# A delta-rule scan re-laid with heads and key channels on partitions, its sums done by matmuls

### What is the reference?

```python
x = x + _L0_attn_a_ref(_layernorm(x), ...)     # delta rule
x = x + _L0_ffn_ref(_layernorm(x), ...)        # 16 experts, top 4, and a shared one
x = x + _L0_attn_b_ref(_layernorm(x), ...)     # causal attention
x = x + _L0_ffn_ref(_layernorm(x), ...)
...
def _step(Sm, inputs):                         # Sm: [batch 16, head 16, d 16, e 16]
    q_t, k_t, v_t, beta_t = inputs
    Sk = jnp.einsum('bhde,bhe->bhd', Sm, k_t)
    delta = v_t - Sk
    Sm = Sm + beta_t[..., None] * jnp.einsum('bhd,bhe->bhde', delta, k_t)
    o_t = jnp.einsum('bhde,bhe->bhd', Sm, q_t)
    return (Sm, o_t)
```

### What does the change do?

The state is turned: partitions now hold 8 heads x 16 key channels e, two halves a of heads lie along the free axis, and each half has 16 value channels d x 16 batches b, that is 256 columns. A sum over e is a sum over 16 partitions: a matmul with a 128 x 128 matrix of blocks of ones (`headsum`) adds it and spreads it over the same 16 partitions at once. The value vector is spread by ScalarE into `vx` (v at the partition of its own d, negated, zero elsewhere) and put into the same PSUM bank by a first matmul of the accumulation (`place`); the second adds S*k, and VectorE takes the result times k off the state. The products with q go to `pq`, and every four tokens 16 matmuls of 128 columns collect the outputs. A token is thus eight VectorE instructions of 256 columns, four matmuls of 256 columns and, on average, four of 128; ScalarE has four instructions of 128 columns more. The two small reductions and the subtraction are gone.

The scan has eight segments of 64 tokens with double buffers for k, v and q, so loading no longer stands between segments: the transposes of a segment are part of its projection, which runs beside the segment before. Two units of 512 rows leave each segment; the outputs come out with channels on partitions, so the transposes and copies ahead of the output projection are gone. The FFN groups are 4, 4, 4, 2, 2, 2, ... units instead of 4, 4, 4, 1, 3, 2, ...; the first attention batch waits for the group of the last two units.

```diff
-GROUPS = [4, 4, 4, 1, 3, 2, 4, 4, 4, 2]
+GROUPS = [4, 4, 4, 2, 2, 2, 4, 4, 4, 2]
+SEG = 64
...
-    misc = Slots([4, 5, 7, 0, 1, 2, 3])
+    misc = Slots([4, 5, 7, 2, 3])
...
+    for t in range(SEQ):
+        if t % SEG == 0:
+            ahead = Strand(project(t // SEG + 1) if t // SEG + 1 < NS else iter(()))
+        expand(t)
+        put("step", t, 0)
+        others()
+        put("step", t, 1)
+        gather(t)
+        if t % SEG == 4 and t >= SEG:
+            turned.add(t // SEG - 1)
+        others()
+        put("step", t, 2)
+        others()
...
-            while 48 + b not in added_up or (b >= 6 and b + 6 not in scattered):
+            while 56 + b // 2 not in added_up or (b >= 6 and b + 6 not in scattered):
...
+        def place(pe, t):
+            pe.wait_ge(s["d_rec"], 48)
+            pe.wait_ge(s["vx"], CH * (t // CH) + CH)
+            for a in range(2):
+                if t:
+                    pe.wait_ge(s["scan"], scan_at(t) - 3 + a)
+                o = e.matmul(U[a], headsum, vx[t // CH % 2][:, t % CH, a, :, :].rearrange("p d b -> p (d b)"), start=True,
+                             stop=False, skip_group_check=True)
+            o.then_inc(s["vm1"], 1)
...
+            elif name == "step":                       # TensorE
+                t, third = u
+                if third == 0:
+                    for a in range(2):
+                        pe.wait_ge(s["scan"], scan_at(t) + 1 + a)
+                        o = e.matmul(U[a], headsum,
+                                     tk[:, a, :, :].rearrange("p d b -> p (d b)"), start=False, stop=True,
+                                     skip_group_check=True)
+                        o.then_inc(s["sk"], 1)
+                elif third == 2 and t + 1 < SEQ:
+                    place(pe, t + 1)
+            elif name == "o_sum":
+                c, lo, hi = u
+                pe.wait_ge(s["scan"], scan_at(CH * c + CH) + (4 if c + 1 < NCH else 2))
+                pe.wait_ge(s["od"], c)
+                for d in range(lo, hi):
+                    o = e.matmul(psum[:, 1, 0:128], pick[:, 15 - d:143 - d],
+                                 pq[c % 2][:, :, :, d, :].rearrange("p t a b -> p (t a) b"), start=(d == 0),
+                                 stop=(d == 15), skip_group_check=True)
+                o.then_inc(s["os"], 1)
...
             elif name == "step":                       # VectorE
-                    e.tensor_tensor(tk[:, :, :, :], S[:, :, :, :], ktt, ALU.mult).then_inc(s["scan"], 1)
...
-                    e.tensor_reduce(skb[:, :, :], tk[:, :, :, :], AX.X, ALU.add).then_inc(s["scan"], 1)
...
+                    for a in range(2):
+                        dv.wait_ge(s["scan"], max(c - 1 + a, 1))
+                        e.tensor_tensor(tk[:, a, :, :], S[:, a, :, :], bc(ks[q % 2][:, i, a, :], 1, 16),
+                                        ALU.mult).then_inc(s["scan"], 1)
                     if t:
+                        outputs(dv, t - 1)
                 elif third == 1:
+                    for a in range(2):
+                        dv.wait_ge(s["sk"], 2 * t + 1 + a)
+                        e.tensor_tensor(to[:, a, :, :], U[a].rearrange("p (d b) -> p d b", d=16),
+                                        bc(ks[q % 2][:, i, a, :], 1, 16), ALU.mult).then_inc(s["scan"], 1)
                 else:
+                    for a in range(2):
+                        dv.wait_ge(s["scan"], c + 3 + lag + a)
+                        e.tensor_tensor(S[:, a, :, :], S[:, a, :, :], to[:, a, :, :], ALU.subtract).then_inc(s["scan"], 1)
...
+            elif name == "v_spread":                   # ScalarE
+                for d in range(4 * r, 4 * r + 4):
+                    o = e.activation(vx[c % 2][:, :, :, d, :], src, ACT.Identity, scale=own_d[:, d:d + 1])
```

More of the change, by code:

```diff
@@ L176, in stages @@
     pblk, pT = Slots([0]), Slots([0])
+    rows_put = set()
     def project(q):
[L179 to L184, removed]
-                yield LIGHT
[L186 to L211, removed]
@@ new lines, in chunk @@
+        def chunk(n):
+            bi, bf = yield from pblk.take()
+            nth[f"px{bi}"] += 32
+            ready = (f"px{bi}", nth[f"px{bi}"])
+            put("p_in", n, bi, bf)
+            yield LIGHT
+            xi, xt = yield from normed(("block", bi), ready, 2, pT)
+            pblk.give(bi, "xt", xt)
+            for m in (2 * n, 2 * n + 1):
+                mi, mf = yield from misc.take()
+                put("p_kq", m, xi, xt, mi, mf)
+                yield LIGHT
+                put("p_q_out", m, mi)
+                yield LIGHT
+                put("p_k_out", m, mi)
+                misc.give(mi, "pke", m + 1)
+                mi, mf = yield from misc.take()
+                put("p_v", m, xi, xt, mi, mf)
+                yield LIGHT
+                put("p_v_out", m, mi)
+                misc.give(mi, "pve", m + 1)
+            pT.give(xi, "pvm", 2 * n + 2)
+            put("p_square", n)
@@ L212, in project, with turned_in @@
             yield LIGHT
-            for i in range(4):
+            put("p_sum", n)
+            while q >= 2 and q - 2 not in rows_put:
                 yield LIGHT
-                put("p_sum", k, i)
+            yield from turned_in("q", n)
+        def turned_in(slot, n):
+            mi, mf = yield from misc.take()
+            put("p_turn", slot, n, mi, mf)
             yield LIGHT
-            put("p_root", k)
+            put("p_load", slot, n, mi)
+            misc.give(mi, "l" + slot, n + 1)
@@ L218, in project @@
+        chunks = [chunk(4 * q + i) for i in range(4)]
+        if q:
+            for c in chunks:
+                yield from c
+        else:
+            yield from staggered(chunks, 3)
+        put("p_beta", q)
+        yield LIGHT
+        put("p_root", q)
+        yield LIGHT
+        put("p_norm", q)
+        yield LIGHT
+        for i in range(4):
+            put("p_scale", 4 * q + i, 1)
+            put("p_scale", 4 * q + i, 0)
             yield LIGHT
-            put("p_norm", k)
+            yield from turned_in("v", 4 * q + i)
@@ L220, in project, with first_rows @@
             yield LIGHT
-            for i in range(8):
-                yield LIGHT
-                put("p_scale", k, i)
+            yield from turned_in("k", 4 * q + i)
             yield LIGHT
     added = {}
-    def first_rows(q, n):
+    def first_rows(u):
         for j in range(4):
+            m = 4 * u + j
             oi, of = yield from xo.take()
-            nth[f"xo{oi}"] += 16
+            nth[f"xo{oi}"] += 32
             v = nth[f"xo{oi}"]
-            put("o_in", q, n, j, oi, of)
+            put("o_in", m, oi, of)
+            yield LIGHT
@@ L234, in first_rows @@
             mi, mf = yield from misc.take()
[L235 to L243, removed]
             nth["ow"] += 1
             ow = nth["ow"]
-            put("o_proj", oc, mi, ci)
-            otc.give(ci, "ow", ow)
+            put("o_proj", m, mi, mf)
@@ L248, in first_rows @@
             yield LIGHT
             nth["oadd"] += 1
-            put("o_add", ow, n, j, mi, oi, v)
+            put("o_add", ow, u, j, mi, oi, v)
             misc.give(mi, "oadd", nth["oadd"])
             xo.give(oi, "oadd", nth["oadd"])
-            added[4 * q + n] = nth["oadd"]
+            added[u] = nth["oadd"]
             yield LIGHT
+        if u % 2:
+            rows_put.add(u // 2)
     def attention(b, norm):
@@ L605, in stages @@
     pT.free = [f for f in pT.free if f[0] == 0]
-    xnT.free = [(i, ("pvm", 16)) for i in range(2)]
+    xnT.free = [(i, ("pvm", 8)) for i in range(2)]
     def clear():
@@ L624, in bank, with expand @@
         return misc.get()
[L626 to L649, removed]
+    def expand(t):
+        if 0 <= (t + 5) // CH < NCH:
+            put("v_spread", (t + 5) // CH, (t + 5) % CH)
@@ new lines, in gather, with others @@
+    def gather(t):
+        c, r = (t - 5) // CH, (t - 5) % CH
+        if 0 <= c < NCH:
+            if r < 3:
+                put("o_sum", c, *((0, 6), (6, 11), (11, 16))[r])
+            if r == 2:
+                put("o_out", c)
+    def others():
+        streams[0].run(HEAD_RATE)
+        streams[1].run(TILE_RATE)
+        streams[2].run(SUM_RATE)
+        ahead.run(PROJECT_RATE)
+        zeros.run(0.2)
+    for t in range(-5, 0):
+        expand(t)
+    put("v_place", 0)
+    for t in range(SEQ):
+        if t % SEG == 0:
+            ahead = Strand(project(t // SEG + 1) if t // SEG + 1 < NS else iter(()))
+        expand(t)
+        put("step", t, 0)
[7 more added lines that the diff above has]
+        others()
+        if t % SEG == SEG - 6:
+            while not ahead.done:
+                ahead.step()
+                advance()
@@ L650, in stages @@
+    put("step_out")
+    for t in range(SEQ, SEQ + 5):
+        gather(t)
+    misc.free += [(0, ("scan", scan_at(SEQ))), (1, ("od", NCH))]
     for i in range(4):
-        xo.give(2 + i, "bred", 32)
```

(140 more changed lines are left out.)

211 lines of the change are left out of this document (73 added, 138 removed).

### Where does the old version spend its time?

The page is one execution under the profiler, slowest core; times in us unless marked ns, Lnnn a source line. Parts: engine busy times, 40 slices in busy tenths (PEclk is TensorE's granted clock), DMA queues, the critical chain, the costliest instruction groups (busy, mean ns, idle before and its releaser), DMA issues.

```text
span 5356.3 us, 68373 instructions
## 1 busy us (share of the span) xinstructions
PE 3307.0 (62%) x19020; PEld 2258.8 (42%) x19020; DVE 4019.8 (75%) x10448; ACT 2021.6 (38%) x4827; POOL 1659.6 (31%) x2671
## 2 busy tenths in 40 slices
PE   7413056175561754426365888787688878887785
PEld 3201034064331643315344555554355545555574
DVE  1999988999889998899935665677566657775543
ACT  3101022032221321103123665565466656665453
POOL 0000001601516014240345214422821164326555
PEclk8555567598665986669767998898789989998998
DMA  1210000264212642136444333441223333443566
GB/s 51 109 56 7 3 12 28 80 184 130 86 35 82 184 130 83 40 111 189 124 142 136 103 103 102 138 121 44 91 82 106 97 124 116 135 118 127 183 208 202
DMA packets 409522, 562.79 MB, mean 105 GB/s; under 512 B 55616, under 2 KB 299456, under 8 KB 408512
## 3 DMA queue, kind: packets, MB, share of 16 engines
q1 hardware_dynamic: 360000, 424.14, 26.0%
q0 software_dynamic: 49152, 134.28, 7.6%
HBM read 349.80 MB, written 208.40 MB: 104 GB/s over the span
## 4 chain that ended last, share of the span: by engine, by line
DVE 47%; PE 29%; issue 9%; ACT 6%; POOL 6%; DMA 3%; SPq 0%; DVEq 0%; ACTq 0%; POOLq 0%
DVE rec L1185 5%; DVE skb L1190 5%; DVE rec L1187 5%; DVE rec L1201 4%; DVE rec L1198 4%; DVE psum L1305 4%; DVE region L1193 4%; PE psum L1104 4%; PE psum L955 3%; POOL xbuck L1770 3%; PE psum L1121 2%; PE psum L899 2%; PE psum L1004 2%; DVE acc L1473 1%; PE psum L1044 1%
## 5 line engine op out<-in xcount | busy, mean ns | idle before, releaser
L1779 POOL DMA_INDIRECT yg<-ybuck,words x512 | 543.8, 1062 | 887.5 <-DMA ybuck<-yrow 415.0
L1104 PE MATMUL psum<-xgT,w 128*128 128x128 f32 x4400 | 631.4, 290 | 29.9 <-DMA w<-in_w13T 9.5
L1104 PEld LDWEIGHTS psum<-xgT,w 128*128 128x128 f32 x4400 | 579.1, 204 | 65.0 <-issue 56.8
L1770 POOL DMA_INDIRECT xbuck<-srow,words x512 | 528.7, 1033 | 152.6 <-issue 126.4
L1121 PE MATMUL psum<-w_w2T,hid 128*128 x1100 | 377.2, 426 | 295.7 <-DVE hid L1457 219.8
L1305 DVE CUSTOM_DVE_ANT_0 psum<-psum,xo 128x128 f32<-128x128 f32 (+3 forms) x1024 | 473.2, 519 | 110.5 <-PE psum L976 108.8
L887 PE MATMUL psum<-w_ident,xn 128*128 128x128 f32 x512 | 106.3, 344 | 721.6 <-ACT xn L1490 711.4
L1659 ACT ACTIVATE xgT<-psum 128x256 f32<-128x256 f32 x662 | 253.7, 383 | 670.2 <-PE psum L1086 668.7
L1624 ACT ACTIVATE region<-psum 128x512 f32<-128x512 f32 (+3 forms) x1024 | 389.3, 452 | 165.7 <-PE psum L993 163.0
L1751 POOL TENSOR_SCALAR_AFFINE_SELECT region<-region 128x128 f32<-128x128 f32 x1024 | 286.1, 298 | 532.5 <-ACT region L1624 522.4
L1131 DVE SCALAR_TENSOR_TENSOR sil<-sil,psum 128x128 f32<-128x128 f32 (+1 forms) x418 | 123.7, 296 | 397.1 <-ACT sil L1674 373.2
(11 more groups left out here) (207 smaller groups left out, 7508.0 us busy)
## 6 DMA issues: line engine op xcount, KB each, us to landing
w<-in_w13T SPq DMA_DIRECT2D x550, 256.0 KB, 3.0
xg<-xbuck SPq DMA_DIRECT2D x662, 128.0 KB
ybuck<-yrow SPq DMA_DIRECT2D x662, 128.0 KB
xbuck<-x SPq DMA_DIRECT2D x40, 512.0 KB, 5.3
x_scratch<-res SPq DMA_DIRECT2D x64, 256.0 KB
acc<-x_scratch SPq DMA_DIRECT2D x128, 128.0 KB
xbuck<-srow,words POOLq DMA_INDIRECT x512
yg<-ybuck,words POOLq DMA_INDIRECT x512
```

Of the source, the lines that this page charges most:

```text
L1104: o = e.matmul(psum[:, mi, half], w13[I % 3][:, k, half], xgT[I % 2][:, k, :], start=(k == 0), stop=(k == 1), skip_group_check=True)
L1770: e.indirect_dma_start(xbuck[g % 2], bass.IndirectOffsetOnAxis(ap=posu[g % 2][:, J - ROWS0[g], k:k + 1], axis=0), srow[J % 2], None).then_ ...
L1779: e.indirect_dma_start(yg[y % 5], None, ybuck[g % 2][0:TILES_OF[g] * 128, :], bass.IndirectOffsetOnAxis(ap=posu[g % 2][:, j, k:k + 1], axi ...
```

### How long did it take before?

| what | value |
|---|---|
| median of three runs | 5348.34 us |
| the three runs | 5348.34, 5352.51, 5339.37 us |
| profiled execution, its own time | 5357.81 us |
| its span | 5356.3 us |
| its granted TensorE clock, mean | 0.794 |
| busy: TensorE / VectorE / ScalarE / GpSimd | 3307.0 / 4019.8 / 2021.6 / 1659.6 us |
| chain that ended last | VectorE 47%, TensorE 29%, issue 9%, ScalarE 6%, GpSimd 6%, DMA 3% |

### What was predicted before the run?

VectorE was taken to bound the scan. From 5348 us, 344 off for the scan, 40 off for the first projection, 60 added before the attention and 40 off within it gave 4984, so 4980 us, range 4690 to 5270.

### Faster or slower?

Change in run time: +1.8%.

The kernel took 5448.43 us (median of four runs) against 5349.97 us before: a ratio of 1.0185, 95% interval 1.0167 to 1.0203. It is 1.9% slower, where 4980 us had been forecast.

A forecast was written before the change was run, and what follows sets the result against it.

The forecast's parts named there:

- VectorE's own saving: In the scan: eight passes of 256 columns make 2.7 us a token instead of 3.94, 630 us less on VectorE.
- TensorE's load: In the scan: new matmuls add about 3 us a token to TensorE's 2.2, some 5 us without overlap.
- the discount: In the scan: a rising clock and overlapping neighbours bring TensorE's some 5 us a token to 3.7 to 4.
- The cost of the queue: In the scan: expert tiles or layer-norm waits in TensorE's queue delay the next token's sum; token put at 4.25 us.
- Start: Ahead of the scan: the first projection halves, about 40 us gained.
- Transition to the attention: Behind the scan: the first attention batch waits for a group of two units instead of one, about 60 us lost.
- The rest: In the attention: fewer first-FFN tiles run beside it, so some 40 us come back.
- The other side: In the scan: TensorE's in-order queue, blocked by other work's waits, sets 5.3 us a token; kernel about 5520 us; slower 0.11.

### Why was the prediction wrong?

The forecast was 4980 us, faster; the kernel took 5448 us, 1.9% slower than before. The main cause: the scan grew from 2493 to 2692 us because the sums moved from VectorE into TensorE's in-order queue. TensorE's busy time in the scan went from 1110 to 2442 us, and VectorE, which lost 324 us of work, stood still for 685 us instead of 162. The two engines together leave almost no gap: of the 2687 us between the scan's first and last product, at least one of them was busy in 2646 us (worked out from their records), so VectorE stands while TensorE works. With TensorE's load in the scan cut by 622 us (most output sums left out, one pass instead of two for the matmuls on the state), the scan was back at 2488 us.

The tokens, sorted by how long TensorE's other matmuls (all but the scan's own) ran in them, show where the time goes (worked out from the records). With none, a token took 3.51 us on average (134 of 511 tokens), less than the 4.52 us of such tokens before (196). With 3 to 4 us of them a token took 6.50 us (88 tokens); before, when the scan had no sums on TensorE, 4.69 us (66). VectorE's own other work accounts for only 0.7 of the 3.0 us between the two kinds now (1.10 us against 0.36 a token).

- **VectorE's own saving.** The forecast put the bare token (one without other work in between) at 2.7 us instead of 3.94, by the distance of the starts. It came to 3.04 us, and with VectorE's other work to 3.92 us a token (2007 / 512) instead of 3.4. The size was off since the two output products read q in steps of 256 bytes: 603 ns each, where the products with k took 422 ns. With a contiguous operand in their place they took 420 ns, and the kernel 5368 us. The Trainium skill, page "SBUF — State Buffer", in its section "Door 1: The DMA port swizzle", says that an access that crosses to a new 16-byte line of SBUF pays a penalty; the 603 ns against 420 agree.
- **TensorE's load: the step that failed.** The forecast had about 3 us a token of new matmuls beside the 2.2 us that TensorE had, some 5 us, and then took the sum down to 3.7 to 4 us, by overlap and a higher clock. The new matmuls measured 3.08 us a token (1575 us, overlaps between their lines counted once), about what had been put down before the discount; the clock did rise, from 0.69 to 0.97, and the whole still came to 4.77 us a token (2442 / 512). The discount was not there to be had, as it was taken off a price that already lay too low: the 0.49 us for a matmul of 256 columns was the mean of one record, and each float32 matmul here is two instructions on the array. In the kernel before, 244 such records were busy for 87.0 us, 0.71 us a matmul; the new ones were busy for 0.55 us a matmul at the higher clock ((571.9 + 552.8) / 2048). In the changed kernel the sums over S*k have 2048 records for 1024 matmuls, and with bfloat16 operands the same line had 1024 records and 286 us instead of 572. The Trainium skill, page "Perfetto Trace Analysis", section "Engine Utilization", divides the array's output rate by two for a float32 mode that it calls FP32_LOW_HIGH. The traces, which do not name the mode, agree record by record: back to back at the upper clock, the starts of records of 256 columns lie 216 ns apart in float32 and 116 ns in bfloat16 (medians, worked out from the records). With two float32 records a matmul, that is 0.43 us against 0.12 us.
- **The cost of the queue.** That TensorE's queue would hold up the next token's sum was named, and priced at about 0.25 to 0.55 us above TensorE's own 3.7 to 4 (4.25 in all). The gap above TensorE's load was right in size, 0.5 us (5.26 - 4.77), but it lies on a larger load, and it takes other work along: VectorE stood 198 us ahead of the recurrence's sums, 244 us ahead of the expert tiles' products and 99 us ahead of the sums behind the output projection. Before, TensorE stood idle for over half of the scan (2493 - 1110 = 1383 us); it ran ahead, and what VectorE asked for was nearly always ready.
- **Neither engine alone.** Taking work off one engine returned less than it took: leaving out 14 of 16 output sums took 307 us off TensorE and 162 us off the scan (kernel 5289 us, one run); one pass instead of two for the matmuls on the state took 389 us off TensorE and 131 us off the scan (5322 us, one run); both together 622 us off TensorE and 204 us off the scan (kernel 5243 us); 167 us off VectorE's passes (the contiguous operand) returned 70 us of scan. Dropping the sums' wait for the product gave 84 us of the kernel and left VectorE standing for 606 us, so the bare hand-over is not the main cause. Asking for the expert tile's product a place later moved 147 us of waiting away from it, put 84 us of it ahead of the recurrence's sums, and gained 17 us. How far the scan would come down if TensorE's other work could step aside for the sums was not measured.
- **The other terms.** Start: 40 us forecast, 74 us gained. Transition to the attention: 60 us loss forecast, 34 us measured. The rest: 40 us forecast, 69 us gained, with more expert tiles of the first FFN done inside the scan (274 instead of 237, by the down projections counted there, two records each). Those tiles are also part of the scan's growth; how large a part was not measured.
- **The other side.** The way in which it could end slower had been named with 5.3 us a token and 5520 us, at a chance of 11%. The token came to 5.26 us; the kernel ended 72 us below that time as the terms outside the scan were better. The mechanism named there was a queue blocked by the waits of other work; that was a small part, as TensorE was idle for only 250 us of the scan (2692 - 2442), 40 of them ahead of the transposes behind a layer norm. The queue was full rather than blocked, so the closeness of the 5.3 us is in part luck.

### What carries over to other kernels?

Before moving sums from a loaded engine to an idle one, ask why that one is idle: here its idle half was the lead that kept everyone else's inputs ready, and putting it inside a recurrence took the lead away. Price the move from the busy time of the form's records, per matmul and not per record (here two records a matmul), at a clock that rows show; do not take overlap off once more, as busy time already holds it. Where both loads come near the token's time, in-order queues that meet once a token can cost more than the longer load: here 4.77 and 3.92 us made 5.26. In such a loop, taking work off either engine returned a part only, a third to a half here.

### What did the runs show of the hardware?

Less work on TensorE went with slower work: with TensorE busy 1820 instead of 2442 us in the scan, the granted clock there fell from 0.97 to 0.74 and the same record of a 512-column matmul from 605 to 866 ns; 0.74 is a mean over stretches at the upper and the lower of the clock's two levels. The kernel before, at 0.69 in its scan, had 824 ns for it. And a VectorE product of 128 x 256 float32 with one operand at 256-byte steps took 603 ns instead of 420 ns, its starts 0.51 us apart (a pair takes 1.12 us) instead of about 0.34.
